# Causal mask of the second attention: from a TensorE product into VectorE's row maximum

### What does this kernel compute?

```python
scores = jnp.einsum('bhqd,bhkd->bhqk', q, k) / math.sqrt(HD)
causal = jnp.tril(jnp.ones((s, s), bool))
scores = jnp.where(causal[None, None], scores, jnp.finfo(jnp.float32).min)
probs = jax.nn.softmax(scores.astype(jnp.float32), axis=-1).astype(q.dtype)
out = jnp.einsum('bhqk,bhkd->bhqd', probs, v)
```

### What does the change do?

The mask products are gone. A mask of 128 by 512 in bf16, zeros and then the triangle, is built once; for tile t its last 128(t+1) columns are used. VectorE adds it to the scores in place in PSUM and takes the row maximum in the same instruction, over all columns of the tile. That maximum isn't negated, so after each pair of tiles a small operation on 128 by 2 values negates two of them, behind a wait for the pair, and releases the exponentials.

```diff
--- before.py
+++ after.py
@@ -278,6 +278,7 @@
                          vv=sb(n + "vv", [P, 2, T]), rn=sb(n + "rn", [P, 2, T]))
                     for n in ("x", "h")]
         nmx = sb("nmx", [P, T])
+        mx2 = sb("mx2", [P, T])
         sm = sb("sm", [P, 2, T])
         rc = sb("rc", [P, T])
         nm1 = sb("nm1", [P, 2, HPC * T])
@@ -285,7 +286,7 @@
         gv = sb("gv", [P, 4, T])
         rcol = sb("rcol", [P, S // 32])
 
-        REGION = 27136
+        REGION = 27216
         region = sb("region", [P, REGION])
 
         def carve(at, shape, dt=F32):
@@ -402,7 +403,8 @@
 
             return PS[:, 2, 0:P] if t == 0 else PS[:, 2, P:3 * P] if t == 1 else PS[:, 1 + t, 0:P * (t + 1)]
 
-        negb, _ = carve(at_hm + KC * S + S, [P], BF16)
+        negb, mask0 = carve(at_hm + KC * S + S, [P], BF16)
+        mask, _ = carve(mask0, [S], BF16)
 
         def split_bank(n):
             return PS[:, SPLIT_BANKS[n % len(SPLIT_BANKS)]]
@@ -840,10 +842,8 @@
                             for j in range(2):
                                 t = 2 * u + j
                                 dst = scores_at(t)
-                                nc.tensor.matmul(dst, qr[:, h % 2, 0, P * t:P * (t + 1)],
-                                                 qr[:, h % 2, 1, 0:P * (t + 1)], start=True, stop=False)
-                                last = nc.tensor.matmul(dst[:, P * t:P * (t + 1)], identb[:], causb[:],
-                                                        start=False, stop=True)
+                                last = nc.tensor.matmul(dst, qr[:, h % 2, 0, P * t:P * (t + 1)],
+                                                        qr[:, h % 2, 1, 0:P * (t + 1)], start=True, stop=True)
                             last.then_inc(*Bn.one())
 
                     def values(h):
@@ -1921,9 +1921,12 @@
                             dve.wait_ge(s_["b_full"], 2 * h + u + 1)
                             for j in range(2):
                                 t = 2 * u + j
-                                sem = (s_["nmax2"], 1) if j else own.one()
-                                nc.vector.tensor_reduce(nmx[:, t:t + 1], scores_at(t), AX.X, ALU.max,
-                                                        negate=True).then_inc(*sem)
+                                nc.vector.tensor_tensor_reduce(scores_at(t), scores_at(t), mask[:, P * (T - 1 - t):S],
+                                                               1.0, -3.0e38, ALU.add, ALU.max,
+                                                               mx2[:, t:t + 1]).then_inc(*own.one())
+                            dve.wait_ge(*own.now())
+                            nc.vector.tensor_scalar(nmx[:, 2 * u:2 * u + 2], mx2[:, 2 * u:2 * u + 2], -1.0, None,
+                                                    ALU.mult).then_inc(s_["nmax2"], 1)
 
                     def add_out(g, t):
                         if g:
@@ -2029,6 +2032,8 @@
 
                     if first:
                         nc.vector.tensor_scalar(negb, identb[:], -1.0, None, ALU.mult).then_inc(s_["neg_ident"], 1)
+                        nc.vector.memset(mask[:, 0:S - P], 0.0).then_inc(*own.one())
+                        nc.vector.tensor_copy(mask[:, S - P:S], causb[:]).then_inc(*own.one())
                     if scanning:
                         nc.vector.memset(mem.da[:, :, :, 0:1], 0.0).then_inc(*own.one())
                         dve.wait_ge(*own.now())
```

### What did one profiled run look like?

One profiled execution on the slowest core, in us unless ns is written; L12 is line 12 of the kernel. 1 busy time (PEld: TensorE's weight loads), 2 busy tenths in 40 slices (PEclk: granted clock), 3 DMA queues, 4 the chain that ended last, 5 costly groups with the idle time before them and its releaser, 6 DMA issues. The chain is left out here.

```text
span 2645.4 us, 28589 instructions
## 1 busy us (share of the span) xinstructions
PE 2228.4 (84%) x9976; PEld 1003.1 (38%) x9976; DVE 1773.0 (67%) x2613; ACT 1279.3 (48%) x2222; POOL 1017.3 (38%) x468
## 2 busy tenths in 40 slices
PE   3557657799988888899988888899988888899989
PEld 1222112455543223355543223355543223455544
DVE  5668886898874654898874654898874664544431
ACT  5445554476642554466642454466642454243421
POOL 2667872386631011387641011387642011100021
PEclk7677678899988999899998999899997999899989
DMA  5575531544424102444424102444424102423211
GB/s 192 174 212 202 176 112 33 181 141 126 128 60 80 45 12 86 133 143 126 127 63 86 45 9 85 127 142 131 127 65 90 45 17 72 123 83 100 90 60 64
DMA packets 94847, 272.06 MB, mean 103 GB/s; under 512 B 15008, under 2 KB 31904, under 8 KB 75504
## 3 DMA queue, kind: packets, MB, share of 16 engines
q1 hardware_dynamic: 69360, 186.33, 25.2%
q10 hardware_dynamic: 25344, 83.90, 9.7%
HBM read 190.35 MB, written 41.68 MB: 88 GB/s over the span
## 5 line engine op out<-in xcount | busy, mean ns | idle before, releaser
L2174 DVE TENSOR_REDUCE nm<-PS 128x1 f32<-128x512 f32 x512 | 333.3, 682 | 205.5 <-PE PS L1069 204.1
L1680 POOL TENSOR_TENSOR region<-region 128x1024 f32<-128x1024 f32 x128 | 395.8, 3093 | 72.9 <-DVE region L1864 34.5
L1669 POOL TENSOR_TENSOR ys<-ys,region 128x1024 f32<-128x1024 f32 x128 | 323.1, 2524 | 222.0 <-DVE region L1882 222.0
L1561 ACT ACTIVATE region<-PS 128x1024 f32<-128x1024 f32 x256 | 258.1, 1022 | 234.8 <-PE PS L1080 230.3
L423 PE MATMUL PS<-ht,pair 128*128 128x512 bf16 x768 | 300.7, 392 | 68.7 <-PEq L440 27.2
L424 PE MATMUL PS<-ht,pair 128*128 128x512 bf16 x768 | 300.2, 391 | 0.0
L425 PE MATMUL PS<-ht,pair 128*128 128x512 bf16 x768 | 299.9, 390 | 0.0
L1069 PE MATMUL PS<-region 96*128 96x512 bf16 x512 | 215.5, 428 | 85.6 <-DVE nm L2174 83.4
L1878 DVE TENSOR_TENSOR_SCAN region<-region 128x1024 f32<-128x1024 f32 x96 | 278.6, 2902 | 5.8 <-POOL region L1680 5.8
L1080 PE MATMUL PS<-region 99*128 99x512 bf16 x512 | 205.2, 421 | 38.4 <-ACT region L1561 36.6
L1334 ACT ACTIVATE region<-PS 128x512 f32<-128x512 f32 (+1 forms) x192 | 101.0, 526 | 236.0 <-PE PS L831 229.1
(11 more groups left out here) (227 smaller groups left out, 4202.0 us busy)
## 6 DMA issues: line engine op xcount, KB each, us to landing
pair<-pair_d SPq DMA_DIRECT2D x96, 1024.0 KB, 5.1
region<-xd_d ACTq DMA_DIRECT2D x128, 256.0 KB, 3.8
region<-region SPq DMA_DIRECT2D x256, 128.0 KB, 2.8
pair<-chunks ACTq DMA_DIRECT2D x24, 1024.0 KB, 7.7
pair_d<-pair ACTq DMA_DIRECT2D x24, 1024.0 KB, 4.8
region<-stk_d SPq DMA_DIRECT2D x120, 128.0 KB, 5.7
stk_d<-region SPq DMA_DIRECT2D x20, 384.0 KB, 3.2
xt<-x SPq DMA_DIRECT2D x4, 1024.0 KB, 5.9
```

Of the source, the lines that this page charges most:

```text
L1561: nc.scalar.activation(pt1[:, n % 2, q - 1:q + 1], src, ACT.Exp, scale=SCALE1).then_inc(*Bf.one())
L1669: nc.gpsimd.tensor_tensor(y, y, mem.bx[:, i % 2], ALU.add).then_inc(s_["y_acc"], 1)
L1680: nc.gpsimd.tensor_tensor(mem.bx[:, i % 2], mem.du[:, NE * u:NE * (u + 1)], mem.bb[:, s % 2].unsqueeze(1).to_broadcast([P, NE, S]), ALU.mu ...
L2174: nc.vector.tensor_reduce(nm1[:, c % 2, i:i + 1], src, AX.X, ALU.max, negate=True).then_inc(*Af.one())
```

### What were the times without the change?

| What | Value |
|---|---|
| Median of 3 runs | 2644.95 us |
| Profiled execution, its own time | 2647.14 us |
| Its span | 2645.4 us |
| TensorE busy (PE) | 2228.4 us, 84% |
| VectorE busy (DVE) | 1773.0 us, 67% |
| ScalarE busy (ACT) | 1279.3 us, 48% |
| GpSimd busy (POOL) | 1017.3 us, 38% |
| Mean granted clock of TensorE | 0.904 |

### What was predicted before the run?

The prediction took TensorE to bound the second attention, even beside the state scan. A gain of 12 us less 4 us of waiting gave about 8 us, so 2637 us, with a range of 2628 to 2654 us.

### Did it help?

Change in run time: +0.7%.

The changed kernel takes 2662.49 us (median of four runs, 2661.06 to 2667.68) against 2644.68 us before: a ratio of 1.007, with a 95% interval from 1.0058 to 1.0082. It is 17.8 us slower. The profiled execution of each has a span of 2665.9 and 2645.4 us.

What follows compares the result with a forecast made beforehand.

Steps and rivals of the forecast that it cites:

- The failed step: 48 scanning heads of the second attention: 29 us of added VectorE work makes TensorE wait for some 4 us.
- VectorE's additions: Second attention: longer fused operation, 50 to 70 ns a tile, and two negations; some 0.6 us a head, 38 us in all.
- little to spare: VectorE beside the state scan: works 80.08 of 83 us, so almost nothing to spare.
- TensorE's gain: Second attention: 256 mask products removed give back 0.17 to 0.2 us a head, 11 to 13 us over 64 heads.
- TensorE to bound the scanning batches too: Second attention beside the state scan: TensorE, working 79.00 of 83 us, sets the pace.
- The rival of the prediction: Fused operation at half pace, VectorE bounds scanning batches, some 2 us more a head, about 2690 us; slower by over 0.2%: 0.20.

### Why was the prediction wrong?

The forecast was 2637 us, about 8 us faster; it came out 17.8 us slower, at 2662.49 us. The failed step is the loss put on VectorE's additions in the scanning batches: of some 29 us of added work TensorE was to wait for some 4 us. Against the kernel that merely leaves the mask products out (2626.93 us) the change costs 34 to 36 us.

**The main cause is the separate negation of the maxima on VectorE, with the wait in front of it.** With the minimum of the negated sum taken in the fused operation, and so no negation, the kernel took 2635.28 us, 27.2 us less than with the change (26.0 us by the differences to the kernel before) and 8.2 us less than before. With the negation added to the kernel before and nothing else, it took 36.5 us more than before. The mask on VectorE and the fused operation are the smaller part: with them and without a negation the kernel took 8.4 us more than with the mask products merely left out (2635.28 against 2626.93 us).

**It acts as time of VectorE, not as a later release of ScalarE.** With the negation kept but its result unused, and ScalarE released ahead of it, the kernel still took 2660.58 us, 13.9 us more than before. In the last batch, without a scan, where VectorE has room (62.36 of 120 us busy), the negations cost nothing: its attention takes 234.4 us with or without them. In the scanning batches VectorE was 80.08 of 83 us busy before the change, so that it had little to spare was read rightly; some 6.1 us of it were three scans that GpSimd held (4.06, 4.42 and 4.42 us, where a free one takes 2.26 to 2.28).

**TensorE's gain was under-sized.** The prediction priced the 256 mask products at 11 to 13 us, from 2.55 us for a head's scores with masks against 2.38 us for products of the same size without them. But 2.38 us was the printed duration, which runs past the start of the next instruction: in the kernel before the products of that row start at 608.45 and the next instruction at 610.67 us, 2.22 us later.

```profile
608.45 2.38 PE L858 MATMUL PS<-region 128*128 128x512 f32 x8
610.67 0.60 PE L831 MATMUL PS<-identf,region 128*128 128x128 f32 x4
```

Measured start to start in the last batch, the scores take 2.55 us with and 2.16 us without masks, 0.39 us a head; with the products left out and nothing else changed the kernel took 16.6 us less than before. By spans that is 6.8 us in the last batch and 10.4 us in the three scanning ones (1776.7 to 1766.3 us from first to last attention).

**Only part of that gain fell where TensorE sets the pace.** The prediction took TensorE to bound the scanning batches too, where it works 79.00 of 83 us. With the products left out, the first six heads of the first batch took 84.5 us as before: nothing came back, since VectorE, held at times by GpSimd, paces them. The next eight heads took 129.8 us against 133.1, 0.41 us a head, which is the whole start-to-start price. There the change loses what it gains: 133.6 us with the negations, 130.3 us with the fused operation alone.

**VectorE's additions were about rightly sized as work and badly sized as loss.** The prediction gave some 0.6 us a head. Measured in one step, the four fused operations take 0.17 us more than the four reductions (1.76 us against 1.59, from 563.16 to 564.75), and the two negations, written as a reduction that GpSimd doesn't hold, 0.45 us more: 0.62 us together, 30 us over 48 scanning heads. But the prediction then took TensorE to wait for "some 4 us of that". The scanning part of the kernel is 1803.9 us with the change and 1766.3 us with the mask products merely left out: the additions cost 37.6 us there. Inside the three attentions they cost 31.3 us (773.8 against 742.5), about all of their work; the other 6.3 us lie between the attentions. The negation is 31.2 us of the 37.6 (1803.9 against 1772.7 without it), the rest of the change 6.4 us. These are single profiled executions; by the medians the additions cost 34 to 36 us and the negation 26 to 27 us of the kernel's time.

**Why more than its own work in the early steps.** VectorE's scan, which is the state scan of the next batch, and GpSimd's products keep each other out: a scan takes 2.28 us free and 4.14 us when it starts 0.36 us after a product, a product 2.35 us free and 4.16 us when it starts 0.27 us after a scan. In the early steps, from the second head to the sixth, a step was 12.67 and 15.76 us in turn before the change; it is 15.2 us every time with it. Every second step used to run without any wait of the scans for GpSimd, 2.28 and 2.26 us each; in the longer ones the second scan started some 0.9 us later and took 4.42 us. The first scan of these longer steps still came 0.27 us ahead of GpSimd's next product, and without negation it came 0.12 us ahead. With the negations VectorE comes after it (0.36 us where the negation is written as a reduction) and waits until the product ends, about 1.9 us, in every step. This is why writing the negation as a reduction, which GpSimd does not hold, changed nothing: its mean fell from 598 to 155 ns, 57 us in all, the mean scan behind it rose from 2681 to 3105 ns, and the kernel took 2661.02 us. In the early steps it is also why one negation a head in place of two gave nothing: it came 0.07 us after the start of GpSimd's product, took 2.31 us, and the kernel took 2662.69 us. The four kernels with different negations behind the fused operation need 89.0 to 89.4 us for the first six heads: what ends VectorE's wait there is the end of GpSimd's operation, whatever came before it.

By the sum of an early step: 12.83 us without any wait and without negation, 0.45 us for the negations and 1.86 us of scan held by GpSimd make 15.14 us, which is what the kernel with the negation as a reduction shows. Without negation the mean of two steps is 14.38 us. So 0.76 us is lost in an early step, 0.45 of it work and 0.31 more waiting.

**The rival of the prediction** was a fused operation at half the pace of the reduction. It runs at nearly the same pace, 728 ns for 512 columns against 681 ns; slower came true by another way.

Not settled. In the next eight heads the negations cost 0.41 us a head (133.6 us with the change against 130.3 without negation), about their work of 0.45 us, and no experiment that holds the order of arrival fixed and changes only the work parts work from waiting there. Nor has a run the wait for the pair without the operation behind it; that most of the 0.45 us is the wait is read from the starts alone (with the negation as a reduction, the accumulator read at 563.86, the negation at 564.04, the next operation at 564.11 us). One negation a head also released ScalarE later, and took 135.2 us for these eight heads against 133.6, so its time as a whole has two possible reasons. And 4.9 of the 31.2 us lie between the attentions (1025.2 us without negation, 1030.1 with the change), where no negation runs; their cause is open, and the 31.2 us are to be read against 26 to 27 us by the medians.

### What carries over to other kernels?

When a change moves work to an engine, price it stage by stage: where the receiving engine is nearly full (80.08 of 83 us here), take its whole added time as loss until a wait shows slack, and count a gain only where the engine that is relieved sets the pace. Take a small dependent operation at its start-to-start price. Ask of a fused operation whether its sign or scale can deliver the result in the form that the next instruction needs: here scale -1 and a minimum, with scale -1 in the exponential, turned a loss of 17.8 us into a gain of 8.2 us. Price a product that goes away by the starts around it, not by its duration or its neighbour's.

### What did the runs show of the hardware that was not expected?

- A VectorE tensor_scalar on 128 by 2 values, 169 ns with GpSimd idle, takes up to 1297 ns beside it, and 2.31 us on 128 by 4 values when it comes just after a GpSimd product of 2.35 us has started. The held one ends 0.03 us after the product. Written as a tensor_reduce it takes 155 ns in the mean. The Trainium skill's rule on the shared ports ("SBUF — State Buffer", section "Who interferes with whom") says which of the two can be held; the trace agrees.
- Such a wait is not removed by changing the instruction that shows it: the scan behind it took 41 of the 57 us over.
- The read of the accumulator, 139 ns, costs nothing when the next operation doesn't depend on it: both start in the same instant (564.56).
- A mask product of 0.22 us in the record, with the next product 0.05 us behind it, costs TensorE about 0.1 us (0.39 us for four).
